# Two box sums of image 0 moved from GpSimd additions to accumulating transfers, and all product sums of the weighted pooling split in two rounded parts

## The chip, the cores and the metric

The kernel runs on one core of one Trainium2 chip. The metric is device time in microseconds (us) of one execution, lower is better. TensorE's granted clock in the profile is a share of 2.4 GHz: 1.0 is 2.4 GHz and 0.5 is 1.2 GHz.

## What is computed

The reference has two stages over a batch of 8 images of 256 channels and 32 x 32 pixels. The first stage starts with a 1x1 convolution to 128 channels (`x_aux`), then runs two chains of three pooling levels each, each level being a 5x5 window pooling of the level before:

```python
def _tmaxavg(x):
    return T_POOL * _maxpool(x) + (1.0 - T_POOL) * (_sumpool(x) / (K * K))
def _rwpool(x):
    c = lax.stop_gradient(jnp.max(x))
    e = jnp.exp(x - c)
    return _sumpool(e * x) / (_sumpool(e) + 1e-06)
...
x_aux = _cbs(x, w_sta, b_sta)
y1 = [x_aux]
y2 = [x_aux]
for _ in range(3):
    y1.append(_tmaxavg(y1[-1]))
    y2.append(_rwpool(y2[-1]))
...
```

Convolutions over both chains, depthwise convolutions, a gate and a residual follow; the second stage is a self-attention over the 1024 pixels of each image. The sum of `e * x` over the whole batch needs the maximum of the level before over all 8 images.

## The kernel before

The work is one program of three phases. All engines run lists of instructions in a fixed order written out by hand; they meet through semaphores.

**Phase A** normalises, runs the first convolution for all 8 images and splits the weights into two rounded parts.

**Phase B** is the weighted pooling (`_rwpool`): 24 steps s = 0 to 23, one for each level and image (8 images a level; `s % 8 == 0` starts a level, whose shift needs the batch maximum). For tile m, one [128 x 1024] array (channels by pixels):

- TensorE turns the level's tile into `ps_t` (8 transposes, L777); ScalarE takes its exponential e (L826) and rounds it to fp32r as `e_hi` (L828); GpSimd computes the remainder `e_lo` (L873); VectorE the product `ey` = e * x (L898, `product`).
- TensorE sums 5x5 boxes by multiplying with a fixed matrix: of e in two passes, `e_hi` and then `e_lo` (L678), into `ps_e`; of the product into `ps_ey`. The product's sum has two forms. In the steps of `WHOLE` (1 to 6 and 11 to 16) `box_sum_whole` multiplies the unrounded fp32 product (L694). In the other steps ScalarE rounds it to `ey_hi` (L834), GpSimd computes `ey_lo` (L878), and TensorE multiplies both parts (L678), as for e.
- ScalarE takes 1 / sum as exp(-ln) (L841, L843); VectorE corrects it by a Newton step (L903 `residual`, L910 `improve`) and multiplies (L919 or, in the last level, L922: `divide`, whose semaphore is `y_done`). L919 also leaves a maximum that `DVE_READ_ACCUMULATOR2` reads out.

In step s the lists read: TensorE `sum_ey(s)`, `turn(s + 2)`, `sum_e(s + 1)`; ScalarE `estimate(s)`, `product_hi(s + 1)` unless `WHOLE`, `exponent(s + 2)`; GpSimd `product_low(s + 1)` unless `WHOLE`, `e_low(s + 2)`; VectorE `product(s + 1)`, `residual(s)`, `improve(s)`, `divide(s)`. `sum_ey(s)` waits for `y_done` of step s - 1, `turn(s + 2)` for `product(s + 1)`.

Beside this, phase B runs levels 1 and 2 of the other chain (`_tmaxavg`) for image 0 alone. At the end of a step VectorE does one part of the window maximum (`maxima`, L323 and L308: two arrays in SBUF are compared, the result stays in SBUF; parts 0 to 6 of level 1 at s = 0 to 6, parts 0 to 5 of level 2 at s = 9 to 14, part 6 at s = 17). GpSimd does the window sum in 6 additions (`box_sum_step`, L288, one a step, at s = 0 to 5 and 10 to 15), for which ScalarE first copies the level into a zeroed frame (`zero_next`, L194: level 1 at the end of phase A, level 2 at s = 9). `mixture` (L332) joins both on VectorE at s = 8 and s = 17.

**Phase C** is the rest, image after image, in a software pipeline. There the same window sums are made by `add_round`, 8 rounds of transfers within SBUF, six of which add to what is there; they are issued by GpSimd, each round after the one before has landed.

SyncE's queue (SP) stores each pooled tile (`levels<-x_all`, 512 KB a step) and loads arrays ahead of phase C.

Of the kernel before, what the change touches and what calls it, by code (L numbers as in the profile page):

```python
# [31 lines left out]
B = 8  # L32
# [72 lines left out]

class Chain:
# [3 lines left out]
    def __init__(self, ctx, nc):  # L110
# [107 lines left out]
    def add_round(self, pool, i, level, n):  # L218

        source, boxes = (self.middle[:, level - 1], self.boxes) if level else (self.ahead, self.ahead_boxes)  # L220
        twos, before = self.twos, 48 * level
        if n == 0 and level:
            self.waited(pool, self.done, i, ready(level))
        elif n == 0:
            self.waited(pool, self.ahead_in, i, 16)
            pool.dma_start(twos[:, PITCH - 2:PITCH + ROWS], source[:, :]).then_inc(self.twos_in.sem, 16)
        if n == 0:
            pool.dma_start(boxes[:, PITCH:PITCH + ROWS], source[:, 2:2 + ROWS]).then_inc(self.boxes_in.sem, 16)
        elif n == 1:
            if level:  # L230
                self.waited(pool, self.twos_begun, i, level)
            else:
                self.waited(pool, self.twos_in, i, 16)
            pool.dma_start(twos[:, PITCH - 2:PITCH + ROWS - 1], source[:, 1:2 + ROWS],
                           accum_op=ALU.add).then_inc(self.rows_added.sem, 16)
        elif n == 2:
            self.waited(pool, self.boxes_in, i, 16 * level + 16)
            self.waited(pool, self.rows_added, i, before + 16)
            pool.dma_start(boxes[:, PITCH:PITCH + ROWS - 2], twos[:, PITCH - 2:PITCH + ROWS - 4],
                           accum_op=ALU.add).then_inc(self.rows_added.sem, 16)  # L240
        elif n == 3:
            self.waited(pool, self.rows_added, i, before + 32)
            pool.dma_start(boxes[:, PITCH:PITCH + ROWS - 2], twos[:, PITCH + 1:PITCH + ROWS - 1],
                           accum_op=ALU.add).then_inc(self.rows_added.sem, 16)
        elif n == 4:
            self.waited(pool, self.rows_added, i, before + 48)
            pool.dma_start(twos[:, 0:PITCH + ROWS], boxes[:, 0:PITCH + ROWS]).then_inc(self.rows_copied.sem, 16)
        elif n == 5:
            self.waited(pool, self.rows_copied, i, 16 * level + 16)
            pool.dma_start(twos[:, 0:ROWS], boxes[:, PITCH:PITCH + ROWS],  # L250
                           accum_op=ALU.add).then_inc(self.columns_added.sem, 16)
        elif n == 6:
            self.waited(pool, self.columns_added, i, before + 16)
            pool.dma_start(boxes[:, 2 * PITCH:PITCH + ROWS], twos[:, 0:ROWS - PITCH],
                           accum_op=ALU.add).then_inc(self.columns_added.sem, 16)
        else:
            self.waited(pool, self.columns_added, i, before + 32)
            pool.dma_start(boxes[:, PITCH:ROWS], twos[:, 2 * PITCH:PITCH + ROWS],
                           accum_op=ALU.add).then_inc(self.columns_added.sem, 16)
# [96 lines left out]
    def mixture_of_added(self, dve, i, level):  # L356
        wait(dve, self.columns_added, i, 48 * level + 48)
        boxes = self.boxes if level else self.ahead_boxes
        self.mixture(dve, i, level, padded2d(boxes[:, PITCH:PITCH + ROWS]), self.work_b if level else self.early)
# [54 lines left out]
def phase_a(nc, x, w, consts, keep, levels, x_all, rmc, box, chain, pooled):  # L414


    with ExitStack() as ctx:
# [81 lines left out]
        def _(act):  # L499
# [38 lines left out]
            chain.zero_next(act, 1)  # L538
# [162 lines left out]
WHOLE = frozenset([*range(1, 7), *range(11, 17)])  # L701


def phase_b(nc, keep, levels, x_all, rmc, box, chain, pooled):


    with ExitStack() as ctx:
# [43 lines left out]
        def _(sp):  # L751
            for m in range(total):
# [9 lines left out]
                if m == 2 * B + 1:  # L762
                    sp.wait_ge(chain.borders, chain.n_borders + 2)
# [55 lines left out]
        def _(act):  # L819
# [34 lines left out]
            for s in range(-2, total):  # L854
# [10 lines left out]
                if s == 9:  # L865
                    chain.zero_next(act, 2)

        @block.gpsimd
        def _(pool):
# [10 lines left out]
            for s in range(-2, total):  # L880
# [4 lines left out]
                for level, begin in ((1, 0), (2, 10)):  # L885
                    if begin <= s < begin + 6:
                        chain.box_sum_step(pool, 0, level, s - begin)
                if s == 2 * B:
                    chain.clear_rows_above(pool)

        @block.vector
        def _(dve):
# [43 lines left out]
            for s in range(-1, total):  # L936
# [75 lines left out]
def phase_c(nc, x, out, keep, levels, box_values, chain, pooled):  # L1012

    with ExitStack() as ctx:
# [176 lines left out]
        def _(pool):  # L1191
            def step(i, conv, attn, chained, ahead):
# [8 lines left out]
                if ahead:  # L1201
                    chain.waited(pool, chain.columns_added, i + 1, 48 * LEVELS)
# [626 lines left out]
```

## Time and profile before

| | |
|---|---|
| median of 3 runs | 1387.88 us (1385.96 to 1389.65) |
| the profiled execution | 1386.19 us, of which the span of its instructions 1384.4 us |
| busy share of the span | TensorE 88%, VectorE 83%, ScalarE 52%, GpSimd 21% |
| phase A | 0 to 88.9 us |
| phase B | 88.9 to 264.1 us, 24 steps |
| phase C | 264 us to the end |

Times in a profile are us from the start of the span. A row of the timeline has the start, the duration, the engine (PE is TensorE, DVE VectorE, ACT ScalarE, POOL GpSimd; a q behind a name is that engine's queue), the line, the operation, output and inputs, and in brackets how long the engine sat idle before it and what released it. Durations of TensorE rows overlap the next row a little; starts do not.

### The profile page before, as it was taken

To read this page: it belongs to the slowest core of one execution; us is meant where nothing else is said; L and a number is where in the kernel's file an instruction comes from. 1 tells how busy PE (TensorE), PEld (TensorE's weight loads), DVE (VectorE), ACT (ScalarE), POOL (GpSimd) and SP (SyncE) were. 2 spreads that over 40 slices of the span, in tenths; PEclk is the share of its full clock that TensorE was granted. 3 is DMA by queue.
4 is the path that set the end of the run, shared out by engine and by line. 5 is a ranking of instruction groups with operands and counts; after the bars stand their busy time and mean duration, and the time that the engine had idled before them with its cause. 6 is when DMAs were issued, how large, how long until landed. Compare 5 with 4: busy or idle time off the path is not lost.

```text
span 1384.4 us, 17815 instructions
## 1 busy us (share of the span) xinstructions
PE 1215.2 (88%) x6730; PEld 1029.6 (74%) x6730; DVE 1147.6 (83%) x1220; ACT 724.3 (52%) x781; POOL 292.4 (21%) x247
## 2 busy tenths in 40 slices
PE   3559899866799989998999899989998999999697
PEld 1249899755678778876887688868886887798596
DVE  7768888799999889988998899889988977985443
ACT  1246767653286347535753575356546543753342
POOL 1566757311111111111111111111111111000000
PEclk9769999888999999999999999999999999999899
DMA  7403123253664666466557645664475457001000
GB/s 285 167 31 91 75 80 127 91 139 83 142 145 98 143 192 123 97 176 155 110 117 194 146 96 127 194 136 96 111 210 132 87 135 196 0 1 62 0 0 31
DMA packets 72303, 159.91 MB, mean 116 GB/s; under 512 B 33088, under 2 KB 35904, under 8 KB 72256
## 3 DMA queue, kind: packets, MB, share of 16 engines
q0 software_dynamic: 23904, 92.11, 29.8%
q1 hardware_dynamic: 47648, 66.85, 14.4%
q8 instruction: 32, 0.52, 0.2%
q10 hardware_dynamic: 704, 0.30, 0.1%
q14 instruction: 15, 0.12, 0.0%
HBM read 41.46 MB, written 25.17 MB: 48 GB/s over the span
## 4 chain that ended last, share of the span: by engine, by line
PE 24%; DVE 18%; issue 17%; DMA 16%; ACT 5%; POOL 0%; DVEq 0%; POOLq 0%; ACTq 0%
PE slot L1299 10%; DMA boxes<-twos 9%; PE ps_level L1299 8%; DMA twos<-boxes 5%; DVE between L1573 4%; DVE a L1573 4%; PE slot L1246 3%; PE slot L1315 2%; DMA twos<-middle 2%; DVE pt_all L1577 2%; ACT between L1428 1%; ACT a L1479 1%; DVE middle L332 1%; DVE c_minus_max L1582 1%; DVE pairs L323 1%
## 5 line engine op out<-in xcount | busy, mean ns | idle before, releaser
L1299 PE MATMUL ps_level<-v_all,pt_all 128*128 128x256 f32 x1536 | 200.2, 287 | 12.9 <-DVE pt_all L1577 10.9
L1299 PEld LDWEIGHTS ps_level<-v_all,pt_all 128*128 128x128 f32 x1536 | 189.4, 192 | 18.2 <-DVE pt_all L1577 15.9
L1299 PE MATMUL slot<-f_all,q_all 128*128 128x512 f32 x768 | 189.7, 397 | 0.0
L1573 DVE SCALAR_TENSOR_TENSOR a<-between,k_columns,a 128x992 f32<-128x992 f32 (+1 forms) x128 | 157.6, 1232 | 6.9 <-ACT a L1428 4.6
L1299 PEld LDWEIGHTS slot<-f_all,q_all 128*128 128x128 f32 x768 | 140.0, 188 | 27.9
L1577 DVE TENSOR_TENSOR pt_all<-slot,pt_all 128x1024 fp32r<-128x1024 f32 x64 | 78.0, 1218 | 38.5 <-ACT pt_all L1442 38.3
L1456 ACT ACTIVATE mixed<-ps_level,row_inv 128x256 f32<-128x256 f32 x64 | 30.2, 472 | 135.0 <-PE ps_level L1299 135.0
L1428 ACT ACTIVATE a<-between,k_columns 128x1024 f32<-128x1024 f32 x64 | 79.3, 1239 | 33.0 <-DVE between L1573 32.1
L1451 ACT CAST v_all<-y 128x1024 fp32r<-128x1024 f32 x32 | 33.8, 1055 | 115.8 <-DVE y L1606 115.6
L1573 DVE SCALAR_TENSOR_TENSOR between<-y,k_columns,between 128x992 f32<-128x992 f32 x64 | 78.8, 1249 | 7.4 <-ACT between L1428 6.2
L1606 DVE SCALAR_TENSOR_TENSOR y<-slot,k_columns,y 128x1024 f32<-128x1024 f32 x32 | 40.8, 1281 | 52.6 <-PE slot L1246 50.7
L1442 ACT CAST pt_all<-slot 128x1024 fp32r<-128x1024 f32 x64 | 65.0, 1016 | 36.7 <-PE slot L1315 35.9
L1582 DVE TENSOR_REDUCE c_minus_max<-slot 128x1 f32<-128x1024 f32 x64 | 78.0, 1219 | 6.1 <-PE slot L1299 5.7
L1437 ACT ACTIVATE pooled<-slot,c_minus_max 128x1024 f32<-128x1024 f32 x64 | 71.6, 1119 | 21.7 <-DVE c_minus_max L1582 21.7
L1573 DVE SCALAR_TENSOR_TENSOR between<-a,k_columns,between 128x960 f32<-128x960 f32 x64 | 77.2, 1215 | 1.1
L1315 PE MATMUL slot<-k_ident,pooled 128*128 128x128 f32 x512 | 67.7, 275 | 10.2 <-ACT pooled L1437 10.2
L873 POOL TENSOR_TENSOR e_lo<-x_all,e_hi 128x1024 fp32r<-128x1024 f32 x24 | 61.3, 2552 | 48.9 <-ACT e_hi L828 48.9
L1315 PEld LDWEIGHTS slot<-k_ident,pooled 128*128 128x128 f32 x512 | 57.1, 141 | 14.1 <-ACT pooled L1437 14.1
L1246 PE MATMUL slot<-f_all,k_c_hi 128*128 128x512 f32 x232 | 64.7, 401 | 0.4 <-DVE y L1606 0.4
L1246 PE MATMUL slot<-f_all,k_c_lo 128*128 128x512 f32 x232 | 63.5, 396 | 0.0
L1246 PE MATMUL slot<-q_all,k_c_hi 128*128 128x512 f32 x232 | 63.5, 395 | 0.0
L1246 PE MATMUL slot<-q_all,k_cv_hi 128*128 128x512 f32 x192 | 60.6, 418 | 1.9 <-ACT q_all L405 1.9
(204 smaller groups left out, 2752.0 us busy)
## 6 DMA issues: line engine op xcount, KB each, us to landing
levels<-x_all SPq DMA_DIRECT2D x32, 512.0 KB, 2.6
boxes<-twos POOLq DMA_DIRECT2D x28, 543.0 KB, 4.8
boxes<-twos POOLq DMA_DIRECT2D x28, 527.0 KB, 4.6
x_all<-in_x SPq DMA_DIRECT2D x8, 1024.0 KB, 12.7
f_all<-levels SPq DMA_DIRECT2D x8, 1024.0 KB, 7.7
x<-in_x SPq DMA_DIRECT2D x8, 1024.0 KB, 6.1
out<-x SPq DMA_DIRECT2D x8, 1024.0 KB, 6.0
twos<-boxes POOLq DMA_DIRECT2D x14, 561.0 KB, 3.0
```

Of the source, the lines that this page charges most:

```text
L873: nc.gpsimd.tensor_tensor(e_lo[:, u], e[u], e_hi[:, u].bitcast(F32), ALU.subtract).then_inc(e_lo_done, 1)
L1246: last = nc.tensor.matmul(slot[:, hs], weights[:, k], inputs(k)[:, hs], start=(at == 0), stop=(at == len(uses) - 1))
L1299: last = nc.tensor.matmul(out, lhs, rhs, start=(n == 0), stop=(n == len(parts) - 1))
L1315: last = nc.tensor.transpose(slot[:, cols(m)], prob[:, cols(m)], keep["ident"][:, :])
L1428: nc.scalar.activation(dst, src, ACT.Identity, scale=keep["taps"][:, s, c, 1:2], bias=keep["b_taps"][:, s, c:c + 1]).then_inc(taps_centre. ...
L1437: nc.scalar.activation(prob[:, :], slots_of["s", t][:, :], ACT.Exp, bias=minus_max[:, t:t + 1], accum_out=row_sum[:, t:t + 1]).then_inc(pr ...
L1442: nc.scalar.copy(pt_hi[:, t % 2], slots_of["t", t][:, :]).then_inc(pt_hi_done.sem, 1)
L1451: nc.scalar.copy(y_hi[:, m], y[:, m]).then_inc(y_hi_done.sem, 1)
L1573: nc.vector.scalar_tensor_tensor(o, u, keep["taps"][:, s, c, tap:tap + 1], o, ALU.mult, ALU.add).then_inc(taps.sem, 1)
L1577: nc.vector.tensor_tensor(pt_lo[:, t % 2], slots_of["t", t][:, :], pt_hi[:, t % 2].bitcast(F32), ALU.subtract).then_inc(pt_lo_done.sem, 1)
L1582: nc.vector.tensor_reduce(minus_max[:, t:t + 1], slots_of["s", t][:, :], AX, ALU.max, negate=True).then_inc(maxed.sem, 1)
L1606: nc.vector.scalar_tensor_tensor(y[:, m], slots_of["c1", m][:, :], keep["b_c1"][:, m:m + 1], y[:, m], ALU.add, ALU.mult).then_inc(gated.se ...
```

## The change

`WHOLE` becomes empty: every product sum runs in two rounded parts, so ScalarE has `product_hi` and GpSimd `product_low` in every step. The 12 additions on GpSimd in phase B go (those of level 0 in phase A stay), with both `zero_next`. In their place stand 2 x 8 rounds of `add_round`, one a step, after `e_low` in GpSimd's list: level 1 at s = -1 to 6, level 2 at s = 9 to 16; round 0 issues two transfers. Part 6 of level 2's maximum and its mixture move from s = 17 to s = 18. The borders are cleared at s = -2 in place of s = 16, and SyncE's load of `twos` for phase C (at m = 17) waits for the last round. Phase C's code changes only in the names of semaphores.

```diff
+class Adds:
+    def __init__(self, counted, name, skipped):
+        def of(what, per, first):
+            return counted(name + what, per * LEVELS, first * per)
...
+        self.adds = Adds(counted, "", -1)
+        self.early_adds = Adds(counted, "early_", 1)
...
+    def add_round(self, pool, i, level, n, early=False):
...
+        adds = self.early_adds if early else self.adds
         if n == 0 and level:
             self.waited(pool, self.done, i, ready(level))
+            if early:
+                pool.dma_start(twos[:, PITCH - 2:PITCH + ROWS], source[:, :]).then_inc(adds.twos_in.sem, 16)
...
         elif n == 1:
-            if level:
+            if early:
+                self.waited(pool, adds.twos_in, i, 16 * level + 16)
+            elif level:
                 self.waited(pool, self.twos_begun, i, level)
...
-            chain.zero_next(act, 1)
...
-WHOLE = frozenset([*range(1, 7), *range(11, 17)])
+WHOLE = frozenset()
...
                 if m == 2 * B + 1:
-                    sp.wait_ge(chain.borders, chain.n_borders + 2)
+                    wait(sp, chain.early_adds.columns_added, 0, 48 * LEVELS)
                     chain.load_first(sp, levels)
...
-                if s == 9:
-                    chain.zero_next(act, 2)
...
-                for level, begin in ((1, 0), (2, 10)):
-                    if begin <= s < begin + 6:
-                        chain.box_sum_step(pool, 0, level, s - begin)
-                if s == 2 * B:
+                if s == -2:
                     chain.clear_rows_above(pool)
+                for level, begin in ((1, -1), (2, 9)):
+                    if begin <= s < begin + ROUNDS:
+                        chain.add_round(pool, 0, level, s - begin, early=True)
...
                 if s == 8:
-                    chain.mixture_of_sums(dve, 1)
+                    chain.mixture_of_added(dve, 0, 1, early=True)
                 if 9 <= s < 15:
                     chain.maxima(dve, 0, 2, s - 9)
-                if s == 17:
+                if s == 18:
                     chain.maxima(dve, 0, 2, 6)
-                    chain.mixture_of_sums(dve, 2)
+                    chain.mixture_of_added(dve, 0, 2, early=True)
```

GpSimd's list before, in steps 1 to 3 of phase B (L873 is `e_low`, L288 an addition of the window sum):

```order
L873 TENSOR_TENSOR e_lo<-x_all,e_hi 128x1024 [waits b_e_hi_done]
L288 TENSOR_TENSOR last<-ahead_boxes 128x1024 [waits chain_summed]
L873 TENSOR_TENSOR e_lo<-x_all,e_hi 128x1024 [waits b_e_hi_done]
L288 TENSOR_TENSOR twos<-last,boxes 128x1024 [waits chain_summed]
L873 TENSOR_TENSOR e_lo<-x_all,e_hi 128x1024 [waits b_e_hi_done]
L288 TENSOR_TENSOR ahead_boxes<-twos 128x1088 [waits chain_summed]
```

The same three steps in the changed kernel (its L893 is `product_low`, its L888 `e_low`):

```order
L893 TENSOR_TENSOR ey_lo<-x_all,ey_hi 128x1024 [waits b_ey_hi_done]
L888 TENSOR_TENSOR e_lo<-x_all,e_hi 128x1024 [waits b_e_hi_done]
L257 DMA boxes<-twos 128x1086 [waits chain_early_boxes_in,chain_early_rows_added]
L893 TENSOR_TENSOR ey_lo<-x_all,ey_hi 128x1024 [waits b_ey_hi_done]
L888 TENSOR_TENSOR e_lo<-x_all,e_hi 128x1024 [waits b_e_hi_done]
L261 DMA boxes<-twos 128x1086 [waits chain_early_rows_added]
L893 TENSOR_TENSOR ey_lo<-x_all,ey_hi 128x1024 [waits b_ey_hi_done]
L888 TENSOR_TENSOR e_lo<-x_all,e_hi 128x1024 [waits b_e_hi_done]
L265 DMA twos<-boxes 128x1122 [waits chain_early_rows_added]
```

A step holds two elementwise instructions on GpSimd in both kernels; the second used to follow `e_low` and to wait for GpSimd itself, and now stands ahead of it and waits for ScalarE's `ey_hi`; an issue of a transfer is added, which waits for the landing of the one before.

TensorE's list before, the middle of a product sum of such a step:

```order
L694 MATMUL ps_ey<-box,x_all 128x192
L694 MATMUL ps_ey<-box,x_all 128x256 x2
L694 MATMUL ps_ey<-box,x_all 128x192
L694 MATMUL ps_ey<-box,x_all 128x64 x2
L694 MATMUL ps_ey<-box,x_all 128x192
```

In the changed kernel the same place reads:

```order
L695 MATMUL ps_ey<-box,ey_hi 128x64 x2
L695 MATMUL ps_ey<-box,ey_hi 128x192
L695 MATMUL ps_ey<-box,ey_hi 128x256 x2
L695 MATMUL ps_ey<-box,ey_hi 128x192
L695 MATMUL ps_ey<-box,ey_lo 128x192
L695 MATMUL ps_ey<-box,ey_lo 128x256 x2
```

The order of the groups (`sum_ey`, `turn`, `sum_e`) is as before; the product's sum is two passes of 10 matmuls for one pass of 10 on unrounded data.

## Rows read from the trace of the kernel before

**Rows 1.** Busy time by engine in level 1 and level 3 of phase B.

```profile
core 0: us, PE busy (x) PEld busy (x) DVE busy (x) ACT busy (x) POOL busy (x), PEclk, DMA share, GB/s
106.50:155.70 49.20, 48.07 (x355) 46.35 (x354) 42.40 (x44) 34.42 (x32) 37.39 (x16) 0.99 0.29 86
222.00:264.10 42.10, 37.32 (x300) 36.65 (x300) 35.40 (x30) 30.67 (x29) 27.71 (x14) 0.92 0.34 126
```

**Rows 2.** Timeline of TensorE: product sums of steps 3, 4, 8, 9 and 11.

```profile
122.21 3.66 PE L694 MATMUL ps_ey<-box,x_all 128*128 128x192 f32 x20
125.70 1.04 PE L777 MATMUL ps_t<-k_ident,x_all 128*128 128x128 f32 x8
...
128.85 3.66 PE L694 MATMUL ps_ey<-box,x_all 128*128 128x192 f32 x20
...
156.23 1.36 PE L678 MATMUL ps_ey<-box,ey_hi 128*128 128x192 f32 x10
...
158.58 1.04 PE L777 MATMUL ps_t<-k_ident,x_all 128*128 128x128 f32 x8
...
166.18 2.34 PE L678 MATMUL ps_ey<-box,ey_lo 128*128 128x192 f32 x10
...
178.85 5.39 PE L694 MATMUL ps_ey<-box,x_all 128*128 128x192 f32 x20 [1.60 <-DVE rmc L919]
```

**Rows 3.** Timeline of VectorE, GpSimd and ScalarE from step 6 to step 7.

```profile
148.30 2.58 DVE L323 TENSOR_TENSOR work_b<-work_b,tall 128x1024 f32<-128x1024 f32 x1
150.81 1.21 DVE L898 TENSOR_TENSOR x_all<-ps_t,x_all 128x1024 f32<-128x1024 f32 x1
...
154.51 1.22 DVE L919 CUSTOM_DVE_ANT_0 x_all<-x_all,ps_ey 128x1024 f32<-128x1024 f32 x1
155.66 0.08 DVE L919 DVE_READ_ACCUMULATOR2_ANT rmc<- 128x1 f32 x1
...
147.41 2.39 POOL L878 TENSOR_TENSOR ey_lo<-x_all,ey_hi 128x1024 fp32r<-128x1024 f32 x1
149.76 3.36 POOL L873 TENSOR_TENSOR e_lo<-x_all,e_hi 128x1024 fp32r<-128x1024 f32 x1
153.18 2.41 POOL L878 TENSOR_TENSOR ey_lo<-x_all,ey_hi 128x1024 fp32r<-128x1024 f32 x1
155.55 2.38 POOL L873 TENSOR_TENSOR e_lo<-x_all,e_hi 128x1024 fp32r<-128x1024 f32 x1
...
152.05 1.05 ACT L834 CAST ey_hi<-x_all 128x1024 fp32r<-128x1024 f32 x1 [0.87 <-DVE x_all L898]
```

**Rows 4.** Timeline of VectorE and GpSimd at the end of step 10.

```profile
178.62 1.13 DVE L308 COPY pairs<-middle 128x64 f32<-128x64 f32 x1
...
177.31 2.36 POOL L873 TENSOR_TENSOR e_lo<-x_all,e_hi 128x1024 fp32r<-128x1024 f32 x1 [2.77 <-ACT e_hi L828]
```

**Rows 5.** Timeline of ScalarE and VectorE at the start of step 10.

```profile
171.69 1.06 ACT L194 COPY boxes<-middle 128x1024 f32<-128x1024 f32 x1
...
174.89 1.29 DVE L903 SCALAR_TENSOR_TENSOR ps_e<-ps_e,eps,x_all 128x1024 f32<-128x1024 f32 x1 [1.46 <-ACT x_all L843]
```

**Rows 6.** Timeline of VectorE and GpSimd in steps 17 to 19.

```profile
231.75 1.29 DVE L903 SCALAR_TENSOR_TENSOR ps_e<-ps_e,eps,x_all 128x1024 f32<-128x1024 f32 x1 [0.92 <-ACT x_all L843]
...
235.47 1.22 DVE L898 TENSOR_TENSOR x_all<-ps_t,x_all 128x1024 f32<-128x1024 f32 x1
237.19 1.29 DVE L903 SCALAR_TENSOR_TENSOR ps_e<-ps_e,eps,x_all 128x1024 f32<-128x1024 f32 x1 [0.50 <-ACT x_all L843]
...
235.08 2.40 POOL L873 TENSOR_TENSOR e_lo<-x_all,e_hi 128x1024 fp32r<-128x1024 f32 x1
238.17 2.40 POOL L878 TENSOR_TENSOR ey_lo<-x_all,ey_hi 128x1024 fp32r<-128x1024 f32 x1 [0.68 <-ACT ey_hi L834]
```

**Rows 7.** Timeline of GpSimd: two rounds of transfers at the start of phase C.

```profile
289.58 0.87 POOL L234 DMA_DIRECT2D twos<-middle  x1 [0.32 <-issue]
296.54 0.85 POOL L239 DMA_DIRECT2D boxes<-twos  x1 [6.09 <-DMA twos<-middle]
```

More of the change, by code:

```diff
@@ L236, in add_round @@
         elif n == 2:
-            self.waited(pool, self.boxes_in, i, 16 * level + 16)
-            self.waited(pool, self.rows_added, i, before + 16)
+            self.waited(pool, adds.boxes_in, i, 16 * level + 16)
+            self.waited(pool, adds.rows_added, i, before + 16)
             pool.dma_start(boxes[:, PITCH:PITCH + ROWS - 2], twos[:, PITCH - 2:PITCH + ROWS - 4],
-                           accum_op=ALU.add).then_inc(self.rows_added.sem, 16)
+                           accum_op=ALU.add).then_inc(adds.rows_added.sem, 16)
@@ L248, in add_round @@
+            pool.dma_start(twos[:, 0:PITCH + ROWS], boxes[:, 0:PITCH + ROWS]).then_inc(adds.rows_copied.sem, 16)
         elif n == 5:
-            self.waited(pool, self.rows_copied, i, 16 * level + 16)
+            self.waited(pool, adds.rows_copied, i, 16 * level + 16)
             pool.dma_start(twos[:, 0:ROWS], boxes[:, PITCH:PITCH + ROWS],
-                           accum_op=ALU.add).then_inc(self.columns_added.sem, 16)
+                           accum_op=ALU.add).then_inc(adds.columns_added.sem, 16)
@@ L252, in add_round @@
         elif n == 6:
-            self.waited(pool, self.columns_added, i, before + 16)
+            self.waited(pool, adds.columns_added, i, before + 16)
             pool.dma_start(boxes[:, 2 * PITCH:PITCH + ROWS], twos[:, 0:ROWS - PITCH],
-                           accum_op=ALU.add).then_inc(self.columns_added.sem, 16)
+                           accum_op=ALU.add).then_inc(adds.columns_added.sem, 16)
         else:
-            self.waited(pool, self.columns_added, i, before + 32)
+            self.waited(pool, adds.columns_added, i, before + 32)
@@ L354, in mixture_of_first, with mixture_of_added @@
         self.mixture(dve, 1, 0, sums, self.early)
-    def mixture_of_added(self, dve, i, level):
-        wait(dve, self.columns_added, i, 48 * level + 48)
+    def mixture_of_added(self, dve, i, level, early=False):
+        wait(dve, (self.early_adds if early else self.adds).columns_added, i, 48 * level + 48)
         boxes = self.boxes if level else self.ahead_boxes
@@ L1162, in step @@
                     if attn:
-                        chain.waited(sp, chain.boxes_in, i + 1, 16)
-                        chain.waited(sp, chain.rows_added, i + 1, 16)
+                        chain.waited(sp, chain.adds.boxes_in, i + 1, 16)
+                        chain.waited(sp, chain.adds.rows_added, i + 1, 16)
                     chain.load_ahead(sp, i + 2, levels)
@@ L1201, in step @@
                 if ahead:
-                    chain.waited(pool, chain.columns_added, i + 1, 48 * LEVELS)
+                    chain.waited(pool, chain.adds.columns_added, i + 1, 48 * LEVELS)
                     chain.add_level(pool, i + 2, 0, end=1)
```

29 lines of the change are left out of this document (14 added, 15 removed).

## The prediction

> **What bounds the kernel now.** Phases A and C keep their instructions, so I read the busy shares by stretch for phase B first, and then its timeline, one engine after another. In level 1 TensorE is busy 48.07 of 49.20 us at a granted clock of 0.99, with VectorE at 42.4 us behind it [rows 1]. One step there is read off TensorE's own row starts: a whole product sum takes 125.70 - 122.21 = 3.49 us, and the next one starts at 128.85, so a step is 6.64 us, of which 3.15 us are the transposes and the two passes over e, back to back [rows 2]. Those 12 `WHOLE` steps are TensorE's. A product sum in two parts takes 158.58 - 156.23 = 2.35 us [rows 2], so TensorE alone would need 3.15 + 2.35 = 5.5 us a step. In level 3, where all is split already, TensorE is busy 37.3 of 42.1 us [rows 1] and no engine is full: the loop `y_done` -> product sum -> e's sum -> ScalarE -> VectorE binds.
>
> The other view that matters is how VectorE and GpSimd get in each other's way. At 148.30 a comparison (L323) takes 2.58 us. GpSimd's `ey_lo` had started at 147.41 and lasted until its next start at 149.76; from there to VectorE's next start at 150.81 are 1.05 us, about the bare comparison. GpSimd's `e_lo` starts at 149.76 and takes 3.36 us where its like take 2.38: it lost the 1.0 us that VectorE worked [rows 3]. So whichever comes second waits until the first one's instruction is over, and a waiting one goes ahead of the other's next. The copy at 178.62 shows it again: 1.13 us, for all the 1.0 us that `e_lo`, begun at 177.31, still had to run [rows 4]. Products, residuals and divisions, which read PSUM, are not stretched: at 154.51 a division runs beside `ey_lo` in its usual 1.22 us [rows 3]. The Trainium skill (SBUF — State Buffer, section "Who interferes with whom") says the same of an instruction with two inputs in SBUF or in a two-port mode against a GpSimd instruction that reads SBUF: one blocks the other completely. By that rule alone, an estimate: each of VectorE's 16 such instructions from s = 0 on can lose up to a GpSimd instruction, some 38 us in all; which of them do is a matter of phase, and rows decide it below.
>
> **The change, part by part.**
>
> *TensorE, 12 product sums.* 3.49 - 2.35 = 1.14 us shorter each [rows 2], 13.7 us in all. It counts only while TensorE is the last to arrive. VectorE has 42.4 us of work in 7.4 steps of level 1, 5.7 us a step, but its order in a step is fixed, and with the comparison (1.14 us) the measured distances are: product at P, division P + 3.70, free at P + 4.85 (150.81, 154.51, 155.66) [rows 3]; so with a free comparison the next product is at P + 6.0. That would be the new step, 0.64 us less than before.
>
> *GpSimd: `ey_lo` in place of an addition.* Same length, 2.4 us, but its place in the step changes, and this is what I expect to decide. Step 7 of before is already built as every step will be. With P = 150.81: `ey_hi` at P + 1.24, `ey_lo` at P + 2.37, `e_lo` at P + 4.74, behind `ey_lo` without a gap; VectorE is done with its division at P + 4.85 [rows 3]. In step 7 it has no comparison to make. In the changed steps it has one, and it comes 0.11 us after `e_lo` has started: it waits until P + 4.74 + 2.35 = P + 7.1, runs 1.1 us, and the next product is at P + 8.2. Nothing in between resets this, since `ey_hi`, `ey_lo` and `e_lo` all hang on P. So the locked step is 8.2 us against 6.64 us: +1.56.
>
> There is a second rhythm. If GpSimd is late by more than the 0.11 us (two issues in a row, a landing waited for), VectorE waits for the rest of `ey_lo` only, goes ahead of `e_lo`, and `e_lo` and the issue come behind it. Then GpSimd's ring is the step: 2.35 + 1.1 + 2.35 + an issue of 0.9 [rows 3, 7], 6.7 us, about the old step.
>
> *Level 1.* The first round's two transfers are issued at s = -1, when GpSimd has time. `e_lo` and comparison then meet as in step 7; I take the locked step for s = 2 to 6. Steps 2 to 5: 4 x 1.56 = 6.2 us. Step 6 was 8.0 us before, since the comparison at 148.30 had already waited 1.4 us of its 2.58 us [rows 3], so it adds 0.2. Step 1, where the small copy meets `e_lo`, adds about 1. Sum +7.5 us. Bounds: the second rhythm throughout, +0.5; locked, with TensorE's sums as slow as at 178.85 now and then [rows 2], +10.
>
> *Level 2.* The copy into the frame (1.06 us at 171.69) stands in ScalarE's list ahead of the logarithm of step 10, and VectorE's residual waits 1.46 us for it in the end [rows 5]: -1.0. The first whole sum, at 178.85, comes after 1.60 us of idle time and takes 5.39 us where its like takes 3.66; split, and as slow, it takes at most twice the 2.34 us that one pass took at 166.18 [rows 2]: -0.7. Steps 15 and 16 have no comparison and gain perhaps 0.3 us each. Round 0 issues two transfers at s = 9, about 1.8 us of GpSimd's time at 0.9 each [rows 7], so GpSimd is late at s = 10 and I take the second rhythm: 4 x 0.1. Sum -1.9, say -2. Bounds: -3; and locked, 4 x 1.56 - 2 = +4.
>
> *Level 3.* The last comparison and the mixture cost nothing at s = 17: behind them VectorE still sat idle for 0.92 us, until ScalarE let it go on at 231.75 [rows 6]. So their leaving gives nothing there. At s = 18 they follow the division that ends at 235.47. `e_lo` runs from 235.08 to 237.4, so the comparison ends at 238.55; the mixture needs its result, and `ey_lo`, ready at 238.17, gets in between for 2.35 us; mixture until 242.05. The product of 235.47 comes 6.6 us later, less the 0.5 us of idle time ahead of 237.19 [rows 6]: +6, of which I let the loop's slack give back 1. Sum +5. Bounds: no collision, 2.4 - 0.5 - 1 = +1; and +6.5.
>
> *Transfers.* 18 issues of 0.55 to 0.9 us on GpSimd, behind `e_low`. A round from issue to next issue is 296.54 - 289.58 = 6.96 us at the start of phase C, with other loads beside it [rows 7]; in a step of 8.2 us it lands in time, in one of 6.7 us GpSimd waits at most 0.3 us, and `ey_lo` stands behind that wait. Cost 0 in the first case, up to 0.3 x 7 a level in the second. The added wait of SyncE at m = 17 has only the load for phase C and the next stores behind it, and a store has 8 steps until its tile is written again: nothing. The removed `zero_next` of level 1 lies in ScalarE's idle time at the end of phase A: nothing.
>
> *Sum.* 7.5 - 2 + 5 = +10.5 us. On the profiled execution's 1386.2 us that is 1396.7; it is 1.7 us under the median of the runs, so I forecast 1387.9 + 10.5 = 1398.4 us.
>
> **The rivals.**
>
> 1. *Both levels locked.* For it: the delay at s = 10 is gone again if GpSimd catches up in the gap that ScalarE's late estimate leaves. +7.5 + 4 + 5 = +16.5: 1404. Chance 0.18.
> 2. *The second rhythm in level 1 too.* The margin is 0.11 us; a little lateness of GpSimd is enough, such as an issue that starts later or a landing waited for. +0.5 - 2 + 4.5 = +3: 1391. Chance 0.25, spread from -1 to +7.
> 3. *Faster: VectorE gets in first.* If an issue of a transfer or its wait puts `e_lo` more than 0.11 us behind the division without making GpSimd's ring longer, that is if GpSimd spends under about 0.2 us on an issue, the steps go to 6.0 us: 12 x -0.64 = -7.7, -1 for the copy, -0.7 for the slow first sum, +4.4 in level 3: -5, 1383. Against it: the issues of phase C take 0.85 us of GpSimd's time [rows 7], and the addition's GpSimd time was no less. The point that decides: GpSimd's instructions and issue together under 6.0 - 1.1 = 4.9 us. Chance 0.10.
> 4. *Transfers land late.* Each step waits for its round: 7 us where stores share the engines, beside the locks: within 2 us of the forecast, on either side. Chance 0.05, and 0.42 for the forecast itself (its own range 1394 to 1402).
>
> **How the numbers follow.** 0.3%, about what a measurement of this kernel can tell from no change, is 4.2 us. The forecast, rivals 1 and 4 are slower beyond it (0.65); of rival 2 about 0.4 is; faster is most of rival 3. Slower 0.75, same 0.16, faster 0.09. The range reaches over rivals 1 and 2, 1387 to 1406, and leaves out the faster case and the worst of the locked one.
>
> **What would show it.** In the profile after: `e_lo` starts 0.1 us ahead of VectorE's division end in steps 2 to 6; the comparisons take 3.3 to 3.5 us there, in level 2 1.2 to 2; products 8.2 us apart, then 6.7; at s = 18 comparison and mixture take over 5 us together; TensorE has gaps of 1 to 2 us in each step and a granted clock under 0.99 in level 1, where it was 0.99 [rows 1]. Phases A and C as long as before. The prediction is wrong if comparisons stay at 1.2 us, if products come under 6.4 us apart, or if GpSimd waits for landings rather than for ScalarE.

## The result, and the profile after

The changed kernel is slower: 1402.49 us (median of 4 runs, 1400.99 to 1406.51) against 1386.92 us (4 runs, 1385.2 to 1389.65). The ratio is 1.0116, 95% interval 1.0096 to 1.0136, or +15.6 us; the forecast was +10.5 us, with 1387 to 1406 us as its range. The profiled execution's span went from 1384.4 to 1399.2 us.

Where the 14.8 us of span are is read from the starts of the products on VectorE (product(0), (8), (17)), the end of the last division, and the start of phase C's second subtraction for `q_all`:

| us | before | after | |
|---|---|---|---|
| product(0) at | 92.9 | 91.6 | -1.3, from before phase B |
| level 1, product(0) to (8) | 57.9 | 62.2 | +4.3 |
| level 2, product(8) to (17) | 62.7 | 66.7 | +4.0 |
| level 3, product(17) to last division | 50.6 | 57.3 | +6.7 |
| into phase C | 5.7 | 7.0 | +1.3 |
| rest | 1114.7 | 1114.4 | -0.3 |

Such a level time is good to 1 to 2 us: of the experiments below, kernels whose level 1 has the same instructions read 62.2 and 63.4 us, and another such pair 56.5 and 54.6 us. The last row reads 1113.6 to 1118.5 us in the profiles below, though no edit touches that work, so a difference of a few us in a single profile's total need not come from phase B.

Busy time by engine over the two stretches that answer to [rows 1] (the second is longer, since level 3 ends later):

```profile
core 0: us, PE busy (x) PEld busy (x) DVE busy (x) ACT busy (x) POOL busy (x), PEclk, DMA share, GB/s
106.50:155.70 49.20, 38.22 (x307) 36.63 (x307) 46.93 (x38) 34.32 (x33) 37.20 (x20) 0.97 0.64 157
222.00:280.00 58.00, 48.30 (x360) 47.15 (x359) 41.69 (x34) 38.31 (x37) 33.23 (x16) 0.88 0.36 122
```

TensorE fell from 48.1 to 38.2 us busy in the same 49.2 us: it gave up the bound, as meant, and VectorE took it with 46.9 us. But VectorE ran fewer instructions in that stretch, 38 for 44; the rise is waiting inside instructions. The timeline of VectorE, then GpSimd, then TensorE in steps 2 to 4, which answers to [rows 3]:

```profile
119.06 3.35 DVE L341 TENSOR_TENSOR work_a<-pairs 128x1024 f32<-128x1024 f32 x1
122.33 1.21 DVE L913 TENSOR_TENSOR x_all<-ps_t,x_all 128x1024 f32<-128x1024 f32 x1
...
127.18 3.35 DVE L341 TENSOR_TENSOR tall<-work_a,pairs 128x1024 f32<-128x1024 f32 x1
130.45 1.21 DVE L913 TENSOR_TENSOR x_all<-ps_t,x_all 128x1024 f32<-128x1024 f32 x1
...
135.30 1.29 DVE L341 TENSOR_TENSOR work_a<-tall 128x1088 f32<-128x1088 f32 x1
...
118.95 2.37 POOL L888 TENSOR_TENSOR e_lo<-x_all,e_hi 128x1024 fp32r<-128x1024 f32 x1
121.27 0.85 POOL L261 DMA_DIRECT2D boxes<-twos  x1
124.70 2.40 POOL L893 TENSOR_TENSOR ey_lo<-x_all,ey_hi 128x1024 fp32r<-128x1024 f32 x1 [2.59 <-ACT ey_hi L851]
127.07 2.37 POOL L888 TENSOR_TENSOR e_lo<-x_all,e_hi 128x1024 fp32r<-128x1024 f32 x1
...
135.30 3.55 POOL L888 TENSOR_TENSOR e_lo<-x_all,e_hi 128x1024 fp32r<-128x1024 f32 x1
...
131.72 1.27 PE L794 MATMUL ps_t<-k_ident,x_all 128*128 128x128 f32 x8 [1.80 <-DVE x_all L913]
132.64 2.43 PE L695 MATMUL ps_e<-box,e_hi 128*128 128x192 f32 x10
```

`e_lo` starts at 118.95, the comparison comes at 119.06 and takes 3.35 us in place of the 1.2 its work needs, until `e_lo` is over; the next step repeats it 8.12 us later (122.33 to 130.45), with P = 122.33, `ey_lo` at P + 2.37, `e_lo` at P + 4.74, the comparison at P + 4.85. TensorE waits for the product, 1.80 us a step. At 131.72 and 132.64 the transposes and the pass over `e_hi` are slower (1.27 and 2.43 us, where the step before had 1.09 and 1.36; the granted clock of 132.64 to 134.50 is 0.50). ScalarE's exponential waits 0.28 us for the transposes (at 133.03), the next `e_hi` comes later, and `e_lo` starts together with the comparison at 135.30: now VectorE goes first, 1.29 us, and GpSimd waits (3.55). That step is 6.1 us long, and the one after it 9.2.

The waits of phase B (us in total, times, longest) say the same in three lines:

```profile
POOL ey_lo L893 <- ACT ey_hi L851: 34.8, 19, 4.8
...
PE ps_t L794 <- DVE x_all L913: 22.1, 12, 3.3
DVE ps_e L918 <- ACT x_all L860: 21.9, 12, 4.1
```

The third, VectorE's idle time for ScalarE, has shrunk (27.7 us before), and GpSimd, which holds the port at the wrong moment, is itself idle for `ey_hi`. GpSimd waits for no landing among the entries of the view.

At s = 18, which answers to [rows 6], VectorE, GpSimd and TensorE:

```profile
241.06 3.32 DVE L341 TENSOR_TENSOR work_b<-work_b,tall 128x1024 f32<-128x1024 f32 x1
244.49 1.23 DVE L350 SCALAR_TENSOR_TENSOR last<-boxes,work_b 128x1024 f32<-128x1024 f32 x1
245.75 1.22 DVE L913 TENSOR_TENSOR x_all<-ps_t,x_all 128x1024 f32<-128x1024 f32 x1
...
240.92 2.38 POOL L888 TENSOR_TENSOR e_lo<-x_all,e_hi 128x1024 fp32r<-128x1024 f32 x1 [0.19 <-ACT e_hi L845]
248.13 2.40 POOL L893 TENSOR_TENSOR ey_lo<-x_all,ey_hi 128x1024 fp32r<-128x1024 f32 x1 [4.83 <-ACT ey_hi L851]
...
247.12 1.06 PE L794 MATMUL ps_t<-k_ident,x_all 128*128 128x128 f32 x8 [3.32 <-DVE x_all L913]
247.94 1.90 PE L695 MATMUL ps_e<-box,e_hi 128*128 128x192 f32 x10
...
253.90 2.33 PE L695 MATMUL ps_ey<-box,ey_lo 128*128 128x192 f32 x10
```

Comparison and mixture hold the product back to 245.75, TensorE is idle for 3.32 us, and its next passes take 2.33 us for 1.31. The windows of TensorE's clock on either side of the idle time:

```profile
238.00:243.50 5.50, 5.07 (x45) 4.92 (x44) 5.43 (x4) 4.60 (x5) 4.78 (x2) 1.00 0.89 328
250.00:256.00 6.00, 6.00 (x30) 6.00 (x30) 3.54 (x4) 3.52 (x4) 3.64 (x3) 0.50 0.22 90
```

The granted clock is 1.00 (2.4 GHz) before and 0.50 (1.2 GHz) after. So the stall is paid twice: once as a wait, once in slow passes behind it. Other kernels below show the same. Rounds alone, thin rounds and issue between have 3.08 to 3.21 us of idle time there, and take 20.2 to 20.4 us from product(20) to product(23). The two with shorter idle time, 1.74 us (one-input reductions) and 2.00 us (one column), take 17.8 and 17.6 us.

### The profile page after: what moved, and what is told of

Its sections match the earlier page's. It is cut to its first block, busy times and chain, and to the rows that moved or that the text cites. A ratio compares the mean times of both kernels' runs of the same rounds, so it can differ in the third digit from the quotient of the medians.

```text
span 1399.2 us, 17870 instructions
## 1 busy us (share of the span) xinstructions
PE 1202.2 (86%) x6730; PEld 1020.0 (73%) x6730; DVE 1167.5 (83%) x1220; ACT 734.9 (53%) x791; POOL 306.5 (22%) x265
## 4 chain that ended last, share of the span: by engine, by line
PE 22%; DVE 18%; issue 17%; DMA 16%; ACT 6%; DVEq 0%; POOL 0%; POOLq 0%; ACTq 0%
PE slot L1314 10%; DMA boxes<-twos 9%; PE ps_level L1314 8%; DMA twos<-boxes 5%; DVE between L1588 4%; DVE a L1588 4%; PE slot L1330 2%; DMA twos<-middle 2%; DVE pt_all L1592 2%; PE slot L1261 2%; ACT a L1494 1%; ACT between L1443 1%; DVE middle L350 1%; ACT y L1436 1%; DVE c_minus_max L1597 1%
## 5 line engine op out<-in xcount | busy, mean ns | idle before, releaser
L1592 DVE TENSOR_TENSOR pt_all<-slot,pt_all 128x1024 fp32r<-128x1024 f32 x64 | 78.0, 1219 | 38.5 <-ACT pt_all L1457 38.2
L1621 DVE SCALAR_TENSOR_TENSOR y<-slot,k_columns,y 128x1024 f32<-128x1024 f32 x32 | 40.9, 1282 | 52.5 <-PE slot L1261 50.6
L1330 PE MATMUL slot<-k_ident,pooled 128*128 128x128 f32 x512 | 67.2, 274 | 10.2 <-ACT pooled L1452 10.2
L888 POOL TENSOR_TENSOR e_lo<-x_all,e_hi 128x1024 fp32r<-128x1024 f32 x24 | 60.8, 2535 | 21.8 <-ACT e_hi L845 21.7
L893 POOL TENSOR_TENSOR ey_lo<-x_all,ey_hi 128x1024 fp32r<-128x1024 f32 x24 | 57.9, 2414 | 34.9 <-ACT ey_hi L851 34.8
```

Source lines behind the costliest of these rows:

```text
L888: nc.gpsimd.tensor_tensor(e_lo[:, u], e[u], e_hi[:, u].bitcast(F32), ALU.subtract).then_inc(e_lo_done, 1)
L893: nc.gpsimd.tensor_tensor(ey_lo[:, u], ey[u], ey_hi[:, u].bitcast(F32), ALU.subtract).then_inc(ey_lo_done, 1)
L1330: last = nc.tensor.transpose(slot[:, cols(m)], prob[:, cols(m)], keep["ident"][:, :])
L1592: nc.vector.tensor_tensor(pt_lo[:, t % 2], slots_of["t", t][:, :], pt_hi[:, t % 2].bitcast(F32), ALU.subtract).then_inc(pt_lo_done.sem, 1)
L1621: nc.vector.scalar_tensor_tensor(y[:, m], slots_of["c1", m][:, :], keep["b_c1"][:, m:m + 1], y[:, m], ALU.add, ALU.mult).then_inc(gated.se ...
```

## The experiments

The theory: in levels 1 and 2 the time is the port lock between VectorE's two-input comparisons and GpSimd's `e_lo`, fixed by phase; in level 3 it is the comparison and mixture moved to s = 18. The rivals: landings of transfers; the new instructions' work as such; one half of the change alone (the split or the rounds). Times are medians, each with its ratio to the kernel before, which ran on the same chip; the level times are of the profiled execution. They came in three groups, of four, four and three kernels, each after the results of the one before.

| | median us | ratio (95%) | levels 1, 2, 3 |
|---|---|---|---|
| before | | 1 | 57.9, 62.7, 50.6 |
| changed | 1402.5 | 1.0116 (1.0096-1.0136) | 62.2, 66.7, 57.3 |
| one-input reductions | 1381.7 | 0.9935 (0.9913-0.9958) | 51.4, 58.7, 54.4 |
| one column | 1393.8 | 1.0037 (1.0020-1.0055) | 56.6, 63.6, 54.3 |
| thin rounds | 1404.0 | 1.0113 (1.0066-1.0160) | 61.9, 67.3, 56.3 |
| rounds alone | 1390.7 | 1.0014 (0.9997-1.0032) | 56.5, 60.9, 57.9 |
| split alone | 1396.9 | 1.0075 (1.0047-1.0102) | 62.0, 66.4, 52.0 |
| comparisons mid-step | 1395.0 | 1.0054 (1.0031-1.0077) | 54.9, 60.9, 58.0 |
| issue between | 1402.5 | 1.0092 (1.0051-1.0132) | 66.0, 61.6, 57.6 |
| late mixture | 1400.6 | 1.0093 (1.0071-1.0115) | 63.4, 67.4, 50.8 |
| the last two together | 1399.0 | 1.0078 (1.0054-1.0102) | 64.0, 70.1, 50.7 |
| mid-step, late mixture | 1386.5 | 0.9984 (0.9966-1.0002) | 55.1, 62.1, 50.8 |
| rounds alone, late mixture | 1383.9 | 0.9969 (0.9949-0.9989) | 54.6, 63.2, 49.2 |

**One-input reductions in place of the comparisons.** Same place, same length, one input.

```diff
+    def reductions(self, dve, level, step):
+        own = Steps(dve, self.done, 0, ready(level) + step)
+        own.wait()
+        own.did(self.nc.vector.reduce_max(self.scrap[:, :], self.work_b[:, :], AX))
...
-                    chain.maxima(dve, 0, 1, s)
+                    chain.reductions(dve, 1, s)
```

> The changed kernel; each comparison of phase B becomes a reduction over one SBUF array of 1024 elements, at the same place in VectorE's list and as long (1.2 us); so the maxima of levels 1 and 2 of image 0 are left out. Mixtures stay. Theory (a lock that only instructions with two SBUF inputs or in a two-port mode need): the reductions run beside e_lo in 1.2 us, steps of 6.0 us, total 1378 us (1374 to 1386). Rival (VectorE simply has too much work at that place, or the product sums in two parts cost the time): as the changed kernel, 1402 us.

Measured 1381.7 us, a good 20 us less than the changed kernel. VectorE and GpSimd there:

```profile
118.40 1.22 DVE L315 TENSOR_REDUCE scrap<-work_b 128x1 f32<-128x1024 f32 x1
119.53 1.21 DVE L919 TENSOR_TENSOR x_all<-ps_t,x_all 128x1024 f32<-128x1024 f32 x1
...
124.39 1.21 DVE L315 TENSOR_REDUCE scrap<-work_b 128x1 f32<-128x1024 f32 x1
125.52 1.21 DVE L919 TENSOR_TENSOR x_all<-ps_t,x_all 128x1024 f32<-128x1024 f32 x1
...
118.34 2.39 POOL L894 TENSOR_TENSOR e_lo<-x_all,e_hi 128x1024 fp32r<-128x1024 f32 x1
```

At 118.40 a reduction starts 0.06 us behind `e_lo`, at the very moment of the step that costs the comparison 2.1 us, and runs its 1.22 us beside it. The step is 5.99 us, the P + 6.0 of the prediction. Levels 1 and 2 are 10.8 and 8.0 us shorter than in the changed kernel, more than the 4.3 and 4.0 us that the change had cost them, so the wait on the port is the cause of the loss in both. The step at s = 18 stays at 10.2 us without it (10.8 in the changed kernel). The Trainium skill (SBUF — State Buffer, section "Who interferes with whom") says that on trn2 a reduction never contends with GpSimd; the row agrees.

**One column.** The comparisons keep two SBUF inputs and their place, but work on one element a partition; the maxima are left out.

```diff
+        self.larger(own, self.work_b[:, 0:1], self.work_b[:, 0:1], self.work_a[:, 0:1])
```

> The comparisons work on one column each (two inputs in SBUF, same place in the list; the maxima are left out). If an instruction of this kind waits out the GpSimd instruction whatever its own length: each takes up to 2.4 us for 0.1 us of work, the step is 7.1 to 7.2 us, level 1 57, level 2 62 us: about 1389 us, 8 us over the kernel with one-input reductions of full length (1381.7). If the two share the port by the amount they read, one column costs nothing: steps under 6 us, level 1 under 51 us, and 1376 to 1381 us.

```profile
126.56 2.30 DVE L345 TENSOR_TENSOR work_b<-work_b,work_a 128x1 f32<-128x1 f32 x1
128.78 1.21 DVE L917 TENSOR_TENSOR x_all<-ps_t,x_all 128x1024 f32<-128x1024 f32 x1
...
126.45 2.38 POOL L892 TENSOR_TENSOR e_lo<-x_all,e_hi 128x1024 fp32r<-128x1024 f32 x1
```

Level 1 took 56.6 us (57 expected), level 2 63.6 (62). An instruction whose work is done in 0.15 us when nothing is in its way takes 2.30 us, as it comes 0.11 us behind `e_lo`; the products are 7.07 us apart. So the price is the wait for the whole GpSimd instruction, not the amount read. The Trainium skill (SBUF — State Buffer, section "Summary: rules for kernel authors") says that with two SBUF inputs against a GpSimd instruction that reads SBUF the one that issues second "fully blocks" until the first is over; this row agrees. The total came out 5 us over the expectation; phase C was 3 us longer than in the changed kernel's profile, which nothing in the edit explains.

**Thin rounds.** All 18 transfers move 34 elements a partition for about 1,090; the window sums are left out.

```diff
+        cut = (lambda ap: ap[:, 0:PITCH]) if early else (lambda ap: ap)
-            pool.dma_start(twos[:, 0:PITCH + ROWS], boxes[:, 0:PITCH + ROWS]).then_inc(adds.rows_copied.sem, 16)
+            pool.dma_start(cut(twos[:, 0:PITCH + ROWS]), cut(boxes[:, 0:PITCH + ROWS])).then_inc(adds.rows_copied.sem, 16)
```

> The changed kernel; the 18 transfers of phase B move 34 elements a partition in place of about 1088, with the same issues and waits; so image 0's window sums of levels 1 and 2 are left out in all but one row. Theory (lock): landings were never waited for, so 1402 us (1398 to 1406). Rival (the transfers delay GpSimd, the stores or the loads): 1390 us or less.

1404.0 us, levels as in the changed kernel: the amount moved costs nothing that shows. The issues themselves stay in this kernel.

**Rounds alone.** `WHOLE` has its 12 steps back; the rounds of transfers stay.

```diff
-WHOLE = frozenset()
+WHOLE = frozenset([*range(1, 7), *range(11, 17)])
```

> The changed kernel with the 12 product sums of steps 1 to 6 and 11 to 16 whole again: the transfers alone, without the second part of the change. Theory: GpSimd has only e_lo and an issue in those steps, e_lo falls where no comparison is, the step is TensorE's 6.64 us again; one collision less than before at step 6 (-1.4), the copy of step 9 gone (-1), the last comparison and mixture at s = 18 cost 1 to 5 us: 1387 us (1383 to 1391). If the transfers were the cause of the loss: 1398 us or more.

Levels 1 and 2 are 1.4 and 1.8 us shorter than before, hardly more than two such times tell apart, and level 3 is 7.3 longer. The loss of level 3 comes with the rounds' half of the change, which moved two instructions to s = 18. The profiled execution is the slowest of the 10 here (1393.98 us).

**Split alone.** The kernel before with `WHOLE` empty: GpSimd keeps its additions, so it has three elementwise instructions a step.

> The kernel before with WHOLE empty and nothing else: the product sums in two parts, with the window sums still added by GpSimd, three elementwise instructions on GpSimd in 12 steps. Theory: GpSimd's ring is 3 x 2.35 plus a comparison of 1.1 us, 8.2 us a step, and up to 2.35 more where a comparison comes second: 1410 us (1402 to 1420), worse than the changed kernel. Rival (the transfers are the costly half): 1395 us or less.

1396.9 us, not 1410, and between the two cases. It is 5.6 us less than the changed kernel, of which level 3, with its last comparison and mixture still at s = 17, has 5.3. Its GpSimd:

```profile
126.97 2.40 POOL L878 TENSOR_TENSOR ey_lo<-x_all,ey_hi 128x1024 fp32r<-128x1024 f32 x1
129.34 2.38 POOL L873 TENSOR_TENSOR e_lo<-x_all,e_hi 128x1024 fp32r<-128x1024 f32 x1
131.69 3.48 POOL L288 TENSOR_TENSOR ahead_boxes<-twos 128x1088 f32<-128x1088 f32 x1
135.12 2.39 POOL L878 TENSOR_TENSOR ey_lo<-x_all,ey_hi 128x1024 fp32r<-128x1024 f32 x1
```

`ey_lo` returns after 135.12 - 126.97 = 8.15 us, without a gap: three instructions of 2.35 and one comparison of 1.1 us that goes ahead of the addition (3.48). The step is the changed kernel's, 8.1 us, by another ring: there GpSimd is idle for the time of the addition, here it works. This is why taking 12 additions off GpSimd gave nothing in levels 1 and 2 beside the split (62.2 and 66.7 against 62.0 and 66.4 us): the lock's phase holds the step at 8.1 us by itself.

**Comparisons mid-step.** In phase B's list of VectorE the comparisons (and mixtures) stand between `product(s + 1)` and `residual(s)`.

```diff
-                if s >= 0:
-                    residual(s)
-                    improve(s)
-                    divide(s)
                 if 0 <= s < 7:
                     chain.maxima(dve, 0, 1, s)
...
+                if s >= 0:
+                    residual(s)
+                    improve(s)
+                    divide(s)
```

> The changed kernel with VectorE's comparisons and mixtures of phase B moved from the end of a step to between the product and the residual of the same step; nothing else moves. Theory (phase of the lock): GpSimd is idle from about 1.1 us before the product to 2.4 us after it, so a comparison there meets no GpSimd instruction, takes 1.2 us, and a step of levels 1 and 2 is 6.0 us, VectorE's own work. 12 steps go from 8.1 to 6.0 us: 1378 us (1373 to 1386), below both kernels. Rival (GpSimd has too much in a step, wherever the comparison stands): the step stays at 6.7 us or more, 1388 to 1393 us. Rival (the transfers cost the time): 1398 us or more.

A miss by 17 us, between the rivals' times (10 runs from 1388.4 to 1399.6; the profiled one is the fastest). Levels 1 and 2 fell by 7.3 and 5.8 us against the changed kernel, so moving out of the phase works, but less than I had expected. VectorE and GpSimd:

```profile
122.18 1.52 DVE L341 TENSOR_TENSOR tall<-work_a,pairs 128x1024 f32<-128x1024 f32 x1
...
128.49 2.02 DVE L341 TENSOR_TENSOR work_a<-tall 128x1088 f32<-128x1088 f32 x1
...
120.23 2.39 POOL L888 TENSOR_TENSOR e_lo<-x_all,e_hi 128x1024 fp32r<-128x1024 f32 x1 [0.58 <-ACT e_hi L845]
...
126.96 2.40 POOL L888 TENSOR_TENSOR e_lo<-x_all,e_hi 128x1024 fp32r<-128x1024 f32 x1 [0.98 <-ACT e_hi L845]
```

The comparison comes 1.13 us after the product's start, and once a step is near 6 us, `e_lo` of the step before is still running then (126.96 + 2.35 = 129.31 against 128.49). The comparisons wait 0.1 to 0.9 us. With two GpSimd instructions of 2.35 in a step of 6 to 6.7 us there are only 1.3 to 2 us free of them, hardly more than a comparison. Level 3 kept its loss of 7 us, which I had let vanish in the expectation.

**Issue between.** GpSimd issues its round between `ey_lo` and `e_lo`, which should make `e_lo` late enough for the comparison to go first.

> The changed kernel; GpSimd issues the round of a step between product_low and e_low, not behind e_low. Nothing is removed and VectorE's order is untouched. Theory (phase of the lock): the issue fills the 0.9 us in which the comparison comes free, the comparison takes 1.2 us and e_lo starts behind it: steps of 6.0 to 6.7 us in levels 1 and 2 in place of 8.1, so level 1 (first to ninth product) 51 to 55 us and level 2 (ninth to eighteenth) 58 to 61 us; level 3 as in the changed kernel. Total 1386 us (1382 to 1391). Rival (GpSimd's load or the landing of the rounds binds): the issue waits for its landing ahead of e_lo now, and the total stays over 1396 us.

A miss too: 1402.5 us; level 1 66.0, level 2 61.6 us. VectorE and GpSimd:

```profile
122.55 4.22 DVE L341 TENSOR_TENSOR work_a<-pairs 128x1024 f32<-128x1024 f32 x1
...
131.54 1.22 DVE L341 TENSOR_TENSOR tall<-work_a,pairs 128x1024 f32<-128x1024 f32 x1
...
122.42 0.85 POOL L261 DMA_DIRECT2D boxes<-twos  x1
123.03 2.65 POOL L888 TENSOR_TENSOR e_lo<-x_all,e_hi 128x1024 fp32r<-128x1024 f32 x1
...
131.37 0.60 POOL L265 DMA_DIRECT2D twos<-boxes  x1
132.25 2.75 POOL L888 TENSOR_TENSOR e_lo<-x_all,e_hi 128x1024 fp32r<-128x1024 f32 x1 [0.28 <-ACT e_hi L845]
```

The comparison of 122.55 comes 0.13 us after the issue's start and 0.5 us before `e_lo`'s, and still waits both out: 4.22 us. The one of 131.54 comes 0.17 us after an issue's start too and runs in 1.22 us; there `e_lo` had to wait for `e_hi`. So an issue alone doesn't stop a comparison, but an `e_lo` that is ready behind the issue gets in first. What ready means can be read from this kernel's trace and that of the last two together. In both, twelve comparisons and copies come 0.13 to 0.43 us after an issue's start with `e_hi` ended before that start: all wait, for 3.0 to 4.3 us. Seven come 0.15 to 0.45 us after the start with `e_hi` ending later: none waits (157.60, 1.22 us, though `e_lo` starts at 158.06 with no idle time). Why is open. The steps in question became 9 us instead of 8.

**Late mixture.** The last comparison moves to s = 15, the mixture to the last step, ahead of its residual, where VectorE waits for ScalarE.

```diff
+                if s == total - 1:
+                    chain.mixture_of_added(dve, 0, 2, early=True)
...
-                if 9 <= s < 15:
+                if 9 <= s < 16:
                     chain.maxima(dve, 0, 2, s - 9)
-                if s == 18:
-                    chain.maxima(dve, 0, 2, 6)
-                    chain.mixture_of_added(dve, 0, 2, early=True)
```

> The changed kernel; the last comparison of level 2 goes from s = 18 to s = 15, and its mixture from s = 18 to s = 23, between that step's wait for the last product and its residual. Theory: level 3 (eighteenth product to the last division) goes from 57.3 back to the 50.6 us of before, and s = 15 takes 2 us more: total 1397.5 us (1395 to 1400). Rival (level 3 is long because of TensorE's clock or of the moved loads, not of the two instructions at s = 18): 1401 us or more.

Level 3 is back at 50.8 us, its length before the change: 6.5 us belong to that move. The total fell by only 2 to 3 us: levels 1 and 2 read 1.2 and 0.7 us longer (level 1 without an edit) and phase C 2 us longer.

**The last two together.**

> Both: the issue between product_low and e_low, and the last comparison at s = 15 and mixture at s = 23. Theory: the sum of both, 1379 us (1376 to 1384), faster than the kernel before by 0.5%. If the two are one effect: as the better of them.

1399.0 us, 20 us over what I had expected. Level 3 took 50.7 us; levels 1 and 2, with 64.0 and 70.1 us, hold the long waits behind an issue (up to 4.3 us) again.

**Mid-step comparisons with the late mixture; rounds alone with the late mixture.** The edits are those above, joined.

> All sums split; comparisons and the first mixture between product and residual, the second mixture at the last step. If the parts add up: level 1 55, level 2 61 and level 3 51 us, 7 us less than with the first move alone: 1388 us in the median (single runs over 10 us, as there), level with before. Rival: as with the late mixture in the changed kernel, levels 1 and 2 take back half of what level 3 gives: 1391 us or more.

> The sums of steps 1 to 6 and 11 to 16 unsplit again, the rounds of transfers kept, and the mixture of level 2 at the last step, ahead of its residual, with its last comparison at s = 15. If the parts add up, level 1 keeps the 56.5 us and level 2 the 60.9 us of the kernel with the rounds alone, level 3 takes the 50.8 us of the one with the late mixture: 7.1 us less than the rounds alone, 1384 us, 0.2 to 0.3% faster than before. Rival: level 3's two instructions only collide elsewhere (the last step, or the transition into phase C) and the gain is 2 to 3 us: 1388 us, level with before.

The first took 1386.5 us (1388 expected), level with before. The second took 1383.9 us (1384 expected; levels 54.6, 63.2 and 49.2 us) against 1388.9 us of the kernel before in the same comparison: 0.9969, 0.9949 to 0.9989. The second beats both kernels. It leaves the product sums of `WHOLE` unsplit and takes the rounds of transfers, with the last comparison and the mixture moved; what that move alone would give the kernel before was not measured. The windows that answer to those of before [rows 1]:

```profile
106.50:155.70 49.20, 48.28 (x366) 46.77 (x365) 41.24 (x44) 34.12 (x34) 32.29 (x18) 1.00 0.69 171
222.00:264.10 42.10, 34.24 (x277) 32.86 (x276) 31.19 (x26) 29.07 (x28) 24.39 (x11) 0.92 0.40 146
```

TensorE is the bound of level 1 again, 48.3 of 49.2 us, and every comparison of s = 2 to 6 takes its own 1.2 to 1.3 us.

## Why the prediction was right in sign, and where it was off

**The bound and the locked step: right.** 8.2 us was forecast, 8.1 measured, with `e_lo` 0.11 us ahead of the comparison; reductions and one column show that the wait on the port makes it.

**Level 1: +7.5 forecast, +4.3 measured.** I set 4 x 1.56 for steps 2 to 5, against 6.64 us each before. Product starts show 27.6 us before (the first of them took 7.6) and 31.5 after, +3.9: the comparison of s = 4 (135.30) slipped out of the lock when slow transposes on TensorE had made `e_lo` late, 15.3 us for two steps in place of 16.3. "Nothing in between resets this" was too strong. Step 6 gave +0.1 (0.2 forecast), step 1 +0.3 (1 forecast).

**Level 2: -2 forecast, +4.0 measured. This step failed.** I took the second rhythm because two issues at s = 9 would make GpSimd late. In the locked step GpSimd isn't short of time. The comparisons of VectorE, then GpSimd:

```profile
173.47 3.32 DVE L341 TENSOR_TENSOR pairs<-middle 128x992 f32<-128x992 f32 x1
...
188.69 3.36 DVE L341 TENSOR_TENSOR work_a<-pairs 128x1024 f32<-128x1024 f32 x1
...
173.36 2.39 POOL L888 TENSOR_TENSOR e_lo<-x_all,e_hi 128x1024 fp32r<-128x1024 f32 x1
175.69 0.60 POOL L239 DMA_DIRECT2D twos<-middle  x1
176.28 0.55 POOL L244 DMA_DIRECT2D boxes<-middle  x1
179.09 2.40 POOL L893 TENSOR_TENSOR ey_lo<-x_all,ey_hi 128x1024 fp32r<-128x1024 f32 x1 [2.26 <-ACT ey_hi L851]
```

The two issues took 1.15 us, not 1.8, and after them GpSimd was idle for 2.26 us, waiting for `ey_hi`. An issue never enters the ring while the comparison holds the product back. The comparisons of s = 9, 11, 13 and 14 took 3.1 to 3.4 us, where 1.2 to 2 was forecast. The forecast also left out the first comparison of level 2 (s = 9, at 173.47): it waits too, and the step from product(10) to product(11) went from 6.0 to 8.1 us. That one depends on the execution, as with the same instructions it took 1.19 us in thin rounds and late mixture. Rival 1 (both levels locked, 1404 us) was nearer to what happened than the forecast, and its +4 for level 2 is the measured number, in part by chance: it holds -1.0 for the copy, and in rounds alone, where the copy is gone too, the two steps around it took 6.0 and 7.5 us (6.0 and 7.4 before), since the small copy of s = 10 now met `e_lo` (1.90 us for 1.13).

**Level 3: +5 forecast, +6.7 measured, by other parts.** The step at s = 18 went from 5.9 to 10.8 us: +4.9, as forecast. But `ey_lo` did not get in between comparison and mixture: it hangs on the product behind them, and started at 248.13. The comparison itself met `e_lo`, by 0.14 us. That the work's leaving at s = 17 gives nothing was wrong: that step fell from 7.6 to 5.8 us. And what I had not counted is TensorE at half its clock after 3.3 us of idle time: product(20) to product(23) took 20.8 us against 17.3, +3.5.

**The total.** 1402.5 us is in the stated range, but just above the forecast's own 1394 to 1402. The misses of the levels, -3.2, +6.0 and +1.7 us, cancel in part, and that is luck.

**Transfers: right**, the amount moved costs nothing (thin rounds), and GpSimd waits for no landing. **Rivals 2 and 3** did not come about. The point named for rival 3, GpSimd's instructions and issue under 4.9 us, did not decide: the issue stands behind `e_low`, and the lock is set before it.

The start of phase B, 1.3 us earlier, and the way into phase C, 1.3 us longer (there ScalarE waits 3.89 us for the load of `q_all`, 2.53 before), cancel. The second is in most of the kernels with rounds or split, but not in all; its cause is open.

## What to carry to other kernels

Taking work off the bounding engine hands the bound to the next chain, and there the phase of a shared port can cost more than was saved: write down when each two-input VectorE instruction arrives against GpSimd's, since a wait that hangs on its own result repeats every step, while the same instruction, 0.1 us earlier against GpSimd's, did not wait (135.30). Ask of each moved instruction which step it lands in and whether that step has slack; here two instructions moved by one step cost 6.5 us. Take the halves of a change apart: the rounds of transfers, with the mixture in the last step and without the split, gave 0.3%, where the whole change cost 1.2%.

## What the runs showed of the hardware

- A two-input VectorE instruction on one element a partition waits 2.2 us for a GpSimd instruction that began 0.11 us before it. A one-input reduction of 1,024 elements at the same moment does not wait. A one-input copy of 64 elements does (181.57 in the changed kernel: 2.35 us, 0.22 at 115.10 in the kernel before).
- When a two-input VectorE instruction and `e_lo` start within 0.03 us of each other, VectorE went first in the four cases of these traces (135.30: 1.29 us against GpSimd's 3.55). With the small copy in its place GpSimd went first in three of five (late mixture, 182.71: 2.51 us for the copy).
- A waiting VectorE instruction mostly goes ahead of GpSimd's next, as the prediction read it, but not always. In thin rounds (150.55, 3.91 us) and late mixture (143.54, 3.92 us) the comparison came in the last 0.5 us of an `ey_lo` and waited out the `e_lo` behind it too.
- A GpSimd instruction whose input was ready before an issue of a transfer began goes ahead of a VectorE instruction that arrives during that issue (4.22 us); with the input ready only later, the VectorE instruction does not wait (1.22 us).
- TensorE's passes of 10 matmuls took 1.31 us before an idle time of 3.32 us and 2.33 us after it, at granted clocks of 1.00 and 0.50; after an idle time of 1.80 us one took 2.43 us (132.64, granted clock 0.50), its like a step earlier, after 1.80 us too, 1.36.
